# Orders at four borders of a Mamba and mixture-of-experts kernel: a PSUM slot, the queues of the last stage, sorting products

### What does this kernel compute?

```python
x = L0_attn_hidden_states                      # (8, 512, 512)
xn = _layernorm(x, axis=-1)
s = _L0_attn_ref(xn, W_in, conv_w, conv_b, A, D, dt_bias, norm_w, W_out)
g = _silu(_L0_ffn_ref(xn, gate_w, w_gate, w_up, w_down, sw_gate, sw_up, sw_down))
return x + s * g

# _L0_attn_ref: 16 heads of 64, state of 128
zxbcdt = hidden_states @ W_in
z, xbc, dt = split(zxbcdt)
xbc = silu(causal_conv1d(xbc, conv_w, conv_b))
dt = softplus(dt + dt_bias)
y = ssd_chunked(x, dt, A, Bs, Cs, D)
return gated_rmsnorm(y, z, norm_w) @ W_out

# _L0_ffn_ref: 8 experts of 352, 2 of them for each token, and a shared one of 704
scores = softmax(x @ gate_w.T)
topk_w, topk_i = top_k(scores, 2)
y = combine(topk_w, topk_i, (silu(x @ w_gate[e]) * (x @ w_up[e])) @ w_down[e])
return y + (silu(x @ sw_gate) * (x @ sw_up)) @ sw_down
```

### What does the change do?

Four orders are changed; no instruction is added or removed but waits. In ring S the transposed dt (`dtt`) gets slot 0 and the dt product (`dtg`) slot 1. In the last chunk VectorE splits both remaining parts of xn ahead of the gating of y. The first down product of a shared batch waits for each part of the hidden layer separately. The eight sorting products stand one place later in TensorE's queue. In the last stage the split of y is written two tiles ahead, behind the work on the next tile; the split of tile 1 so stands ahead of all else.

```diff
-            uses = {"S": ["dtg", "dtt", "sums"], "D": []}
+            uses = {"S": ["dtt", "dtg", "sums"], "D": []}
...
-                        if c:
+                        if c + 1 == C:
+                            turned(c - 1)
+                            turned(c)
+                            gate_y(c - 1)
+                        elif c:
                             gate_y(c - 1)
                             turned(c - 1)
-                        if c + 1 == C:
-                            turned(c)
...
                 def down(b, t):
 
                     pe.wait_ge(sh_done, b * C + t + 1)
-                    if t == 0:
-                        pe.wait_ge(hid_lo, b * NJ + NJ + 2)
-                        if is_now(b, 0):
-                            pe.wait_ge(ws_lo, NJ + 2)
+                    if t == 0 and is_now(b, 0):
+                        pe.wait_ge(ws_lo, NJ + 2)
                     m = 0
                     for j in range(NJ):
+                        if t == 0:
+                            pe.wait_ge(hid_lo, b * NJ + j + 3)
...
-                        if is_now(b, 1) and 2 <= j <= 3:
-                            place(4 + j)
-                    if is_now(b, 0):
-                        place(0)
+                        if is_now(b, 1) and 2 <= j <= 4:
+                            place(3 + j)
                     if not is_now(b, B - 1):
                         if i == 0:
                             gate_up(b + 1, two, 1, 0)
                         else:
                             gate_up(b + 1, two + 1, 0, 0)
                     if is_now(b, 0):
-                        place(1)
+                        place(0)
...
                     for t in range(C):
                         down(b, t)
                         if is_now(b, 0):
-                            place(2 + t)
+                            place(1 + t)
...
                     hidden(b, NJ - 1)
-                    if is_now(b, 0):
-                        heat(2)
                     if not is_now(b, B - 1):
                         product(b + 1, 0)
                     if is_now(b, 0):
-                        for n in range(3, 6):
+                        for n in range(2, 6):
                             heat(n)
...
                     act.wait_ge(moe_done, b * C + t + 1)
                     s.activation(moe[t][:, :], moe[t][:, :], ACT.Silu).then_inc(silu_done, 1)
 
+                split_y(0, 1)
                 silu(0, 0)
 
                 def batch(b, last):
                     for t in range(C):
                         if not (last and t == C - 1):
-                            split_y(*after_tile(b, t))
                             silu(*after_tile(b, t))
+                        if not (last and t >= C - 2):
+                            split_y(*after_tile(*after_tile(b, t)))
...
+                split_y(0, 1)
                 experts_part(0, 0)
 
                 def batch(b, last):
                     for t in range(C):
                         if not (last and t == C - 1):
-                            split_y(*after_tile(b, t))
                             experts_part(*after_tile(b, t))
                         combine(b, t)
+                        if not (last and t >= C - 2):
+                            split_y(*after_tile(*after_tile(b, t)))
```

### Where does the old version spend its time?

The page is one execution under the profiler, slowest core; times in us unless marked ns, Lnnn a source line. Parts: engine busy times, 40 slices in busy tenths (PEclk is TensorE's granted clock), DMA queues, the critical chain, the costliest instruction groups (busy, mean ns, idle before and its releaser), DMA issues. The chain is left out here.

```text
span 1901.3 us, 30350 instructions
## 1 busy us (share of the span) xinstructions
PE 1815.4 (95%) x10198; PEld 1507.0 (79%) x10199; DVE 1041.5 (55%) x1756; ACT 810.4 (43%) x1524; POOL 577.7 (30%) x579
## 2 busy tenths in 40 slices
PE   4999999999999998999999998989999999998999
PEld 3877777777778786777777777989888988896887
DVE  5777777777776868843333333243333233325776
ACT  3656564747565666322222333333333333332332
POOL 1243443425161526300000201232333233327442
PEclk9999999999999999999999998999999999998999
DMA  7130303030302023514222223532333233327996
GB/s 223 67 129 4 132 9 123 11 121 14 118 22 110 33 99 136 200 56 167 102 109 110 99 70 124 185 107 72 112 120 109 83 117 128 112 71 257 350 339 220
DMA packets 99540, 226.82 MB, mean 119 GB/s; under 512 B 18865, under 2 KB 33201, under 8 KB 95409
## 3 DMA queue, kind: packets, MB, share of 16 engines
q1 hardware_dynamic: 79520, 189.04, 27.5%
q0 software_dynamic: 11360, 37.23, 6.3%
q10 hardware_dynamic: 8624, 0.10, 0.2%
HBM read 144.54 MB, written 81.79 MB: 119 GB/s over the span
## 5 line engine op out<-in xcount | busy, mean ns | idle before, releaser
L1571 PE MATMUL psG<-xsT_hi,we_hi 128*128 128x256 f32 (+1 forms) x888 | 250.6, 282 | 1.5 <-DVE xsT_lo L1691 1.5
L1571 PE MATMUL psG<-xsT_hi,we_lo 128*128 128x256 f32 (+1 forms) x888 | 250.7, 282 | 0.0
L1571 PE MATMUL psG<-xsT_lo,we_hi 128*128 128x256 f32 (+1 forms) x888 | 249.8, 281 | 0.0
L456 PE MATMUL psD<-xnT_hi,w_in_hi 128*128 128x512 f32 x576 | 227.2, 394 | 0.0
L456 PE MATMUL psD<-xnT_lo,w_in_hi 128*128 128x512 f32 x576 | 225.3, 391 | 0.0
L456 PE MATMUL psD<-xnT_hi,w_in_lo 128*128 128x512 f32 x576 | 225.3, 391 | 0.0
L372 POOL TENSOR_TENSOR seg_rhs_hi<-upto,dA_hi 128x1024 fp32r<-128x1024 f32 x64 | 135.9, 2145 | 242.9 <-DVE dA_lo L811 242.9
L1698 DVE TENSOR_TENSOR hid<-psG,gate 128x256 f32<-128x256 f32 (+1 forms) x111 | 46.2, 421 | 293.7 <-ACT gate L1637 293.7
L767 DVE SCALAR_TENSOR_TENSOR acc<-psD,cw,acc 128x511 f32<-128x511 f32 (+2 forms) x240 | 168.5, 744 | 28.9 <-ACT acc L624 25.3
L1571 PEld LDWEIGHTS psG<-xsT_hi,we_hi 128*128 128x128 f32 (+1 forms) x888 | 160.6, 181 | 3.6 <-issue 1.9
L1571 PEld LDWEIGHTS psG<-xsT_lo,we_hi 128*128 128x128 f32 (+1 forms) x888 | 160.7, 181 | 1.5
(11 more groups left out here) (241 smaller groups left out, 4276.6 us busy)
## 6 DMA issues: line engine op xcount, KB each, us to landing
expert_rows<-eo SPq DMA_DIRECT2D x74, 256.0 KB, 2.5
mixer_y<-ybuf SPq DMA_DIRECT2D x32, 512.0 KB, 2.6
s_y_in<-mixer_y SPq DMA_DIRECT2D x32, 512.0 KB, 3.3
y_raw<-mixer_y SPq DMA_DIRECT2D x32, 512.0 KB, 6.3
xrow<-_attn_hidden_states_dram SPq DMA_DIRECT2D x9, 1024.0 KB, 6.5
xn_rows<-xrow SPq DMA_DIRECT2D x8, 1024.0 KB, 4.8
xn_turned<-xnT_hi SPq DMA_DIRECT2D x8, 1024.0 KB, 8.4
xn_turned<-xnT_lo SPq DMA_DIRECT2D x8, 1024.0 KB, 10.3
```

Of the source, the lines that this page charges most:

```text
L456: ins = t.matmul(dst, w[s][:, k, j * P:(j + 1) * P], xnT[m][:, k, :], start=(n == 0), stop=(n == 3 * KH - 1))
L1571: ins = t.matmul(psG[0:rows, j, g, 0:PAIR], we[slot][a][:, c0:c0 + rows], xsT[c][:, k, :], start=(m == 0), stop=(m == 3 * KH - 1))
```

### What were the times without the change?

| | |
|---|---|
| median of 3 runs | 1901.79 us (1900.76 to 1902.65) |
| profiled execution | 1903.16 us, its span 1901.3 us |
| TensorE (PE) busy | 1815.4 us, 95% |
| VectorE (DVE) busy | 1041.5 us, 55% |
| ScalarE (ACT) busy | 810.4 us, 43% |
| GpSimd (POOL) busy | 577.7 us, 30% |
| mean granted TensorE clock | 0.985 |

### Faster or slower?

Faster: a run takes 0.62% less time than it did.

The changed kernel takes 1891.96 us, the median of 6 runs (1887.74 to 1893.60), beside 1902.22 us before (6 runs, 1900.76 to 1906.34). The ratio is 0.9938 with a 95% interval of 0.9923 to 0.9954: between 8.8 and 14.6 us faster, 11.8 us at the middle (the two medians are 10.3 us apart). The profiled execution took 1887.89 us, its span is 1886.0 us, which is 15.3 us under the profiled span of before.

What follows compares the result with a forecast made beforehand. TensorE, busy for 95% of the span, was taken as the bound, so only its idle time and slow clock behind it count: 3.0 + 1.9 + 0.3 + 3.3 = 8.5 us, hence 1893.3 us, range 1889.5 to 1897.5.

Steps and rivals of the forecast that it cites:

- The batch borders: At 7 borders the dt product starts about 1.0 us earlier; the next product's slot keeps about 0.45 us, 3 us in all.
- The last shared batch: Down product of the last shared batch no longer waits for its last split, which early chunks need not: 1.9 us.
- The last stage: The second tile's 5.1 us wait goes, a new one of about 3 us comes at the third: 3.3 us gained.
- The sorting products: Their 4.2 us of waits mostly stay as idle time, for a hid product behind the same work: 0.3 us gained.
- The case against: Border and last stage only swap waits for equal ones; 1.9 us remain, 1900 us; chance within 0.2% 0.12.

### Why was the prediction right in its direction and range, and where its terms were off?

The forecast was 1893.3 us with a range of 1889.5 to 1897.5, out of a gain of 8.5 us; 1891.96 us was measured, a gain of 11.8 us by the ratio (8.8 to 14.6). The forecast gain lies just under that interval. Two of its terms were too small and one too large, so that the measured time came within 1.3 us of the forecast is partly luck. The main cause of the gain is that TensorE, busy for 95% of the time, idles less: its waits at the four places went from 18.3 to 8.3 us, 5.5 us of that at the seven batch borders of the first stage. At the end of the shared stage it also no longer runs at the lower clock behind such a wait, which gives 1.6 us. By stretches of the profiles the four parts measure about 5.1 + 3.6 + 0.5 + 2.5 = 11.7 us.

**The batch borders: right mechanism, size too small (3 us forecast, 5.1 us measured).** The prediction said that the dt product starts about 1 us earlier at each of 7 borders, but that the product behind it uses the PSUM slot of y3 (the last chunk's y) and is held until VectorE's addition has read it, so that 0.45 us remain. Both halves hold. The batch period was 89.98 us before and 89.25 us with the two changes at the border alone (the swapped PSUM slot, and the splits of xn ahead of the gating): 0.73 us for each border, 5.1 us in seven, and that run took 0.9964 of the time before. With only the PSUM slot swapped the period was 89.43 us, so the swap gives 0.55 us and the splits ahead of the gating, by difference, 0.18 us. With the gating moved behind the addition the period fell to 88.72 us, which shows that the addition was the limit.

What was off is the sum. In the timeline before, the next product starts at 665.96 and the addition ends at 665.23, which with the assumed 0.2 us for the hand-over (from the end of the addition to the start of the product) leaves 0.53 us and not 0.45. No run shows the 0.2 us: the hand-over took 0.05 us. And the addition was taken to start no earlier, while it starts 3.82 us after VectorE's last multiplication ahead of the gating and the splits (the first line is from before, with the addition at 664.00; the second from the changed kernel, with the addition at 658.21) instead of 4.00 us:

```profile
660.00 1.22 DVE L821 TENSOR_TENSOR yoff<-psD,ex 128x1024 f32<-128x1024 f32 x1
```

```profile
654.39 1.21 DVE L821 TENSOR_TENSOR yoff<-psD,ex 128x1024 f32<-128x1024 f32 x1
```

Of the 0.53 + 0.15 + 0.18 us some 0.11 us is lost again, because behind the wait the second product follows the first after 0.34 us instead of 0.23 us. That makes 0.75 us, beside the 0.73 us measured.

**The last shared batch: the wait was right, the clock behind it was left out (1.9 us forecast, 3.6 us measured).** The prediction counted the 1.9 us wait for the last split and nothing behind it, without a reason. With only the down products changed, so that they wait for each part of the hidden layer by itself, the stretch from the last gate product to the expert stage took 24.9 us instead of the 28.5 us of a kernel that keeps the wait. With the wait kept and the idle time filled by products that nobody reads, the granted clock behind it stayed at 1.00 (2.4 GHz) where it was 0.59 and 0.72 with the idle time, partly at 1.2 GHz, and the batch's down products took 17.2 us instead of 18.7. The prediction had seen such slow clock behind the 5.1 us wait of the last stage and didn't look for it behind the shorter ones. The Trainium skill, TensorE: Matmul & The Clock Gate, Part 1: The HAM clock gate, puts it as "the default state is throttled, and activity releases the throttle"; the traces agree: filler that computes nothing of use kept the clock at 1.00.

**The last stage: right mechanism, size somewhat too large (3.3 us forecast, 2.5 us measured).** The forecast was that the 5.1 us wait of the second tile goes and a new one of about 3 us comes at the third tile, whose split stands behind the second tile's expert rows. The changed kernel shows both, in the waits of VectorE and TensorE:

```profile
1712.09 0.81 DVE L1866 SCALAR_TENSOR_TENSOR c_moe<-c_picked,weight,c_moe 128x512 f32<-128x512 f32 x1 [1.41 <-DMA c_picked<-expert_rows,c_which]
...
1716.70 0.50 PE L1818 MATMUL psY<-wo_hi,yT_hi 128*128 128x512 f32 x1 [3.01 <-DVE yT_lo L1858]
```

And the clock falls behind the new wait as it did behind the old one (windows, granted clock in the third column from the end):

```profile
1714.00:1717.00 3.00, 0.30 (x1) 0.30 (x2) 2.71 (x4) 1.39 (x2) 2.53 (x3) 1.00 0.51 113
1717.00:1720.00 3.00, 3.00 (x10) 2.34 (x9) 2.58 (x5) 1.58 (x2) 2.46 (x6) 0.62 1.00 344
1720.00:1723.00 3.00, 3.00 (x12) 2.37 (x11) 1.70 (x2) 0.00 (x0) 2.77 (x5) 0.81 0.98 353
```

In the kernel before, behind its 5.1 us wait:

```profile
1726.00:1729.00 3.00, 2.92 (x7) 2.34 (x8) 2.79 (x5) 1.40 (x2) 2.47 (x5) 0.50 0.35 105
1729.00:1732.00 3.00, 3.00 (x12) 2.35 (x11) 2.64 (x3) 0.18 (x1) 2.78 (x5) 0.73 0.80 210
```

The two waits differ by 2.1 us, and the windows by (0.12 + 0.08) x 3 us = 0.6 us of clock, an estimate; the stage shows 2.5 us. From its first to its last product the stage takes 182.4 us in four of the five kernels with the old order (181.8 us in the fifth) and 179.7 to 179.9 us in the three with the new. The wait alone doesn't give the stage's length: with the old order it was 4.2 to 6.2 us long, the shorter the more of the first tile ran at the lower clock, because it ends with the second tile's split, which stands behind the landing of the expert rows. Only the start of the stage changes: past it, the order of VectorE's and ScalarE's work is the same in both kernels.

**The sorting products: right that nearly nothing comes of them (0.3 us forecast, about 0.5 us measured).** The longer wait, 3.0 us for a one-hot matrix, became 3.7 us for a hid product that stood behind the same vector work, as forecast. It lies ahead of the first down product; from the first gate product to there it is 46.5 to 48.3 us in the five kernels with the old order and 46.3 to 47.4 us in the three with the new, so no gain shows. The shorter wait of 1.2 us went. From the first down product to the last gate product of the shared stage it is 342.5 to 342.6 us in four kernels with the old order and 342.0 to 342.1 us in three with the new. That less than 1.2 us is left there fits with one more sorting product standing inside this stretch (seven instead of six), but this part was not run by itself, so the 0.5 us is a difference between kernels that also differ elsewhere.

**What the two profiles show beyond that doesn't come from the change.** Their spans differ by 15.3 us. In the profile before, this last stretch took 344.3 us, 1.7 us more than in the four others with the old order, because the clock fell behind the 1.2 us wait. The windows behind that wait, in the kernel before and in the one with the filled wait, whose orders are the same there:

```profile
840.00:844.00 4.00, 4.00 (x13) 3.15 (x12) 3.77 (x4) 0.00 (x0) 0.00 (x0) 0.60 0.39 131
```

```profile
840.00:844.00 4.00, 4.00 (x19) 3.34 (x18) 3.96 (x4) 0.00 (x0) 0.00 (x0) 1.00 0.40 127
```

Another 1.2 us arose in the first batch, ahead of any border. There too kernels of the same order differ: in the four with the old border order the dt product of the second batch starts at 122.5 to 124.1 us, and the kernel before is the latest. The changed kernel's profiled execution, at 1887.89 us, was also ahead of its own median by 4 us.

**The case against didn't come.** The strongest way to no gain was said to be that the earlier dt product swaps one wait for another of equal length, and that the last stage does so too. The new wait at a border is 0.2 us against 1.0 us, and in the last stage 3.0 us against 5.1 us.

### What carries over to other kernels?

On an engine that is busy for 95% of the span, a wait can cost twice: once for itself, and once for the clock behind it. Read the granted clock in a window behind each wait before you price it; here it fell behind the 1.9 us wait in three profiles of three, and behind none of the seven waits of 1.0 us. When a product starts earlier, follow the slots of the products behind it: the next holder of a slot, here the addition that reads it, sets what is kept, and what stands ahead of that reader in its queue is the next thing to move (the gating behind the addition gave another 0.53 us per border). A border that runs seven times is worth more (5.1 us here) than its 0.7 us looks beside a single wait of 5 us, of which 2.5 us were gained.

### What did the runs show of the hardware?

The wait of 1.9 us ahead of the last shared batch's down products brought the granted clock down in all three traces that kept it (0.72, 0.59 and 0.57 in the 4 us behind it), and the down products then took 18.7 to 18.8 us instead of 17.2. Right ahead of that wait TensorE ran eight products of 2 columns, with 0.6 us of idle time among them; eight products of 512 columns in place of the wait alone kept the clock at 1.00. A wait of 1.2 us brought the clock down once and did not in four other traces with the same wait (clock 0.60 against 1.00, 1.7 us); that of 1.0 us at each of the seven batch borders left 1.00 behind it, in every window of 4 us that follows one in the profile before. So one and the same wait can have two prices, and what decides between them is open here.

The expert stage, with seven waits of up to 5.1 us in every kernel, took between 528.2 us and 534.0 us in the eight profiles (the two kernels and six variants) while its waits were the same, more than any one of the four gains studied here. The clock fits with it: summed over eight windows of 66 us from the stage's start, the granted clock is 7.80 in the kernel before, 7.75 with the changes at the batch borders alone and 7.71 in the kernel before with the 1.9 us wait filled. That is an estimate of 3.3 and 5.9 us of clock lost against the kernel before, and the stage took 3.3 and 5.4 us longer. The same section of the Trainium skill says that the number of products that run at the lower clock when a kernel starts is "run-variable"; these profiles show the like behind waits, with 5.8 us between them in that stage.
